# Softplus in a selective scan: max(raw, 0) + log(1 + e) as one VectorE instruction from PSUM, with two sums left on GpSimd

### What is the reference?

```python
DI, N, R, K = 384, 16, 12, 4
dts, Bs, Cs = (x_dbl[:, :, :R], x_dbl[:, :, R:R + N], x_dbl[:, :, R + N:])
delta = jax.nn.softplus(jnp.einsum('bkrl,kdr->bkdl', dts, dt_w) + dt_b[None, :, :, None])
A = -jnp.exp(A_logs)
# ssm_scan, per position t
h = jnp.exp(d_t[..., None] * A) * h + (d_t * u_t)[..., None] * B_t[:, :, None, :]
return (h, jnp.einsum('bkdn,bkn->bkd', h, C_t))
```

### What was edited?

ScalarE no longer makes max(raw, 0). VectorE makes max(raw, 0) + log(1 + e) in one instruction at the head of a body, out of PSUM, and GpSimd takes the rounding term from that; its third sum is gone. ScalarE makes |raw|, e, log(1 + e) and 1 + e of the next unit between the last four exponentials of a body, and (1 + e) - 1 in the next body. `raw` stays in its bank until VectorE has read it, and TensorE's waits follow. The first stage's softplus is recast in the same way, with other banks.

```diff
-        u_rs = sb("u_r", [128, 2, DT, UC])
+        u_s = sb("u_s", [128, DT, UC])
...
-        V0 = 4
+        V = [6, 4, 5]
...
                         if first and kh > 0:
-                            pe.wait_ge(u_relu, ONE + it * US + min(kh * BODIES + 1, US))
+                            pe.wait_ge(u_sum, ONE + it * US + min(kh * BODIES + 1, US))
                             pe.wait_ge(du_ready, gu)
                             turn(CB, kh, BODIES - 1)
                         elif not first and kh + 1 < KH:
-                            pe.wait_ge(u_relu, ONE + gu + 1)
+                            pe.wait_ge(u_sum, ONE + gu + 1)
                             pe.wait_ge(du_ready, gu)
                             turn(CB, kh + 1, i - 1)
                         if follows:
@@ -411,6 +411,7 @@
                         on_kh, on_i = (kh + 2, 0) if last else (kh + 1, i + 1)
                         if on_kh < KH:
                             pe.wait_ge(turn_ready, it * BODIES_L + BODIES + kh * BODIES + i)
+                            pe.wait_ge(u_sum, ONE + gu + 1)
                             unit(on_kh, on_i)
...
                     pe.wait_ge(v_du, (it + 1) * DT)
-                    pe.wait_ge(v_relu, (it + 1) * DT)
-                    pe.wait_ge(u_relu, ONE + it * US + 1)
                     pe.wait_ge(bt_ready, KP * (it + 1))
                     for c in range(TC):
-                        turn((Y0, Y0 + 1, Y0 + 2, CB)[c], 0, c)
+                        turn((Y0, Y0 + 1, Y0 + 2, V[1])[c], 0, c)
...
-                        nc.scalar.activation(v_e[:, d, :], ps[:, V0 + d, :], ACT.Abs).then_inc(v_abs, 1)
-                        nc.scalar.activation(v_r[:, d, :], ps[:, V0 + d, :], ACT.Relu).then_inc(v_relu, 1)
+                        nc.scalar.activation(v_e[:, d, :], ps[:, V[d], :], ACT.Abs).then_inc(v_abs, 1)
...
-                        def positive():
-                            nc.scalar.activation(u_r[:, :, :], raw, ACT.Relu).then_inc(u_relu, 1)
...
                         def logarithm():
+                            act.wait_ge(u_exp, gu + 1)
+                            act.wait_ge(u_sum, ONE + gu)
                             nc.scalar.activation(u_l[:, :, :], u_e[:, :, :], ACT.Ln, bias=one_t[:, :]).then_inc(u_ln, 1)
-                        return [absolute, positive, exponential, plus_one, minus_one, logarithm]
-
-
-                    for step in unit_steps(0, it * US)[:2]:
+                        return [absolute, exponential, logarithm, plus_one, minus_one]
+
+
+                    for step in unit_steps(0, it * US)[:4]:
...
                         between = {}
                         if kh + 1 < KH:
-                            between |= dict(zip(range(3, 7), unit_steps(i, gu)[2:]))
+                            between |= {3: unit_steps(i, gu)[4]}
                         if kh + 2 < KH or (kh + 2 == KH and not last):
-                            between |= dict(zip((10, 11), unit_steps(i + 1, gu + 1)[:2]))
+                            between |= dict(zip(range(8, 12), unit_steps(i + 1, gu + 1)[:4]))
...
+                    act.wait_ge(v_sum, it * DT + 1)
                     copy_b(0, it * BODIES_L)
...
+                        dve.wait_ge(v_ln, it * DT + d + 1)
+                        dve.scalar_tensor_tensor(out=v_r[:, d, :], in0=ps[:, V[d], :], scalar=0.0, in1=v_l[:, d, :],
+                                                 op0=ALU.max, op1=ALU.add).then_inc(v_sum, 1)
                         dve.wait_ge(v_step, it * DT + d + 1)
-                        dve.tensor_tensor(v_r[:, d, :], v_r[:, d, :], v_w[:, d, :], ALU.subtract).then_inc(v_sum, 1)
                         dve.wait_ge(v_sum, it * DT + d + 1)
-                        dve.wait_ge(v_ln, it * DT + d + 1)
-                        dve.tensor_tensor(delta(0)[:, d, :], v_r[:, d, :], v_l[:, d, :], ALU.add).then_inc(v_delta, 1)
+                        dve.tensor_tensor(delta(0)[:, d, :], v_r[:, d, :], v_w[:, d, :], ALU.subtract).then_inc(v_delta, 1)
...
+                            def positive_and_log():
+
+                                dve.wait_ge(u_ln, gu + 1)
+                                dve.wait_ge(delta_ready, FREE_U + gu)
+                                dve.scalar_tensor_tensor(out=u_s[:, :, :], in0=ps[:, CB, 0:DT * UC].rearrange("p (d c) -> p d c", d=DT),
+                                                         scalar=0.0, in1=u_l[:, :, :], op0=ALU.max, op1=ALU.add).then_inc(u_sum, 1)
+
+                            if kh + 1 < KH:
+                                positive_and_log()
                             times_b(0)
...
                     def unit_lost(parity, gu):
-                        u_e, u_r = u_es[:, parity, :, :], u_rs[:, parity, :, :]
 
                         pool.wait_ge(u_w0, gu + 1)
-                        pool.tensor_tensor(u_w[:, :, :], u_w[:, :, :], u_e[:, :, :], ALU.subtract).then_inc(u_lost, 1)
+                        pool.tensor_tensor(u_w[:, :, :], u_w[:, :, :], u_es[:, parity, :, :], ALU.subtract).then_inc(u_lost, 1)
+
+                    def unit_delta(kh, i, gu):
+
                         pool.wait_ge(u_lost, gu + 1)
-                        pool.wait_ge(u_relu, ONE + gu + 1)
-                        pool.tensor_tensor(u_r[:, :, :], u_r[:, :, :], u_w[:, :, :], ALU.subtract).then_inc(u_sum, 1)
-
-                    def unit_delta(kh, i, parity, gu):
-                        u_r = u_rs[:, parity, :, :]
-
-                        pool.wait_ge(u_sum, gu + 1)
-                        pool.wait_ge(u_ln, gu + 1)
-                        pool.tensor_tensor(delta(kh)[:, :, bass.ds(i * UC, UC)], u_r[:, :, :], u_l[:, :, :], ALU.add)\
+                        pool.wait_ge(u_sum, ONE + gu + 1)
+                        pool.tensor_tensor(delta(kh)[:, :, bass.ds(i * UC, UC)], u_s[:, :, :], u_w[:, :, :], ALU.subtract)\
                             .then_inc(delta_ready, 1)
```

More of the change, by code:

```diff
@@ L198, in build_program @@
         xd_summed = sem("xd_summed")
-        v_ready, v_abs, v_relu, v_exp, v_w1, v_ln = sem("v_ready"), sem("v_abs"), sem("v_relu"), sem("v_exp"), sem("v_w1"), sem("v_ln")
+        v_ready, v_abs, v_exp, v_w1, v_ln = sem("v_ready"), sem("v_abs"), sem("v_exp"), sem("v_w1"), sem("v_ln")
         v_step, v_sum, v_delta, v_du = sem("v_step"), sem("v_sum"), sem("v_delta"), sem("v_du")
@@ L208, in build_program @@
         y_evac, carry_saved = sem("y_evac"), sem("carry_saved")
-        u_ready, u_abs, u_relu, u_exp, u_w1, u_ln = sem("u_ready"), sem("u_abs"), sem("u_relu"), sem("u_exp"), sem("u_w1"), sem("u_ln")
+        u_ready, u_abs, u_exp, u_w1, u_ln = sem("u_ready"), sem("u_abs"), sem("u_exp"), sem("u_w1"), sem("u_ln")
         u_w0 = sem("u_w0")
@@ L352, in _ @@
                     for d in range(DT):
-                        pe.matmul(ps[:, V0 + d, :], dt_columns(0, d), x_rows(0, DTS, R + 1)[:, 0:HALF],
+                        pe.matmul(ps[:, V[d], :], dt_columns(0, d), x_rows(0, DTS, R + 1)[:, 0:HALF],
                                   start=True, stop=True).then_inc(v_ready, 1)
@@ L497, in _ @@
             act.sem_inc(xc_ready, ONE)
-            act.sem_inc(u_relu, ONE)
             def load_exp_and_log():
@@ L577, in unit_steps @@
                     def unit_steps(i, gu):
-                        u_e, u_r = u_es[:, i % 2, :, :], u_rs[:, i % 2, :, :]
+                        u_e = u_es[:, i % 2, :, :]
                         raw = ps[:, CB, 0:DT * UC].rearrange("p (d c) -> p d c", d=DT)
@@ L693, in _ @@
                     for c in range(TC):
-                        keep_turn((Y0, Y0 + 1, Y0 + 2, CB)[c], 0, c, it * BODIES_L + c)
+                        keep_turn((Y0, Y0 + 1, Y0 + 2, V[1])[c], 0, c, it * BODIES_L + c)
                     for kh in range(KH):
@@ L697, in _ @@
                             act.wait_ge(v_delta, (it + 1) * DT)
+                            act.wait_ge(turn_ready, it * BODIES_L + TC)
                             act.wait_ge(bt_ready, KP * (it + 1))
@@ L748, in _ @@
             dve.sem_inc(conv_tap, ONE)
+            dve.sem_inc(u_sum, ONE)
             dve.sem_inc(out_ready, ONE)
@@ L1045, in _ @@
                                     if nn == 1 and kh + 1 < KH:
-                                        unit_delta(kh + 1, i, parity, gu)
+                                        unit_delta(kh + 1, i, gu)
                                         unit_du(kh + 1, i, gu)
```

### Where does the old version spend its time?

One profiled execution on the slowest core, in us unless ns is written; L12 is line 12 of the kernel. 1 busy time (PEld: TensorE's weight loads), 2 busy tenths in 40 slices (PEclk: granted clock), 3 DMA queues, 4 the chain that ended last, 5 costly groups with the idle time before them and its releaser, 6 DMA issues.

```text
span 28393.0 us, 377928 instructions
## 1 busy us (share of the span) xinstructions
PE 24024.8 (85%) x77112; PEld 11738.0 (41%) x77112; DVE 22724.8 (80%) x19296; ACT 20405.6 (72%) x36044; POOL 20230.3 (71%) x10948
## 2 busy tenths in 40 slices
PE   8888888888888888888888888888888888888888
PEld 4444444444444444444444444444434444444443
DVE  8877777777887777877788777777778877777777
ACT  7777777777777777777677777777767777777776
POOL 7766677667777667766777767776777777667667
PEclk9999999999999999999999999999999999999999
DMA  2222222222222222222222222222222222222222
GB/s 80 70 69 69 69 69 69 69 69 65 80 70 69 69 69 69 70 69 68 65 80 70 69 69 69 70 69 69 69 66 79 70 69 69 69 69 69 69 68 64
DMA packets 1021174, 1983.04 MB, mean 70 GB/s; under 512 B 114832, under 2 KB 114960, under 8 KB 1014032
## 3 DMA queue, kind: packets, MB, share of 16 engines
q1 hardware_dynamic: 1019408, 1962.36, 22.2%
HBM read 1939.88 MB, written 22.02 MB: 69 GB/s over the span
## 4 chain that ended last, share of the span: by engine, by line
issue 24%; PE 23%; DVE 19%; POOL 19%; ACT 11%; POOLq 1%; DMA 1%; DVEq 1%; ACTq 0%; SPq 0%
POOL hb L1041 14%; PE ps L389 10%; DVE hb L864 10%; PE ps L305 7%; DVE y L810 4%; DVE hb L844 3%; ACT scaled L639 2%; ACT ps L668 2%; PE ps L382 2%; POOL work L1007 2%; ACT a_side L668 2%; POOL u_w L997 2%; ACT y L617 2%; PE ps L295 1%; PE ps L337 1%
## 5 line engine op out<-in xcount | busy, mean ns | idle before, releaser
L1041 POOL TENSOR_TENSOR hb<-hb,crep 128x1536 f32<-128x1536 f32 x4608 | 15883.4, 3454 | 1124.1 <-DVE hb L864 921.4
L389 PE MATMUL ps<-hb,cst 128*128 128x512 f32 x27648 | 13655.3, 632 | 2426.5 <-POOL hb L1041 1838.4
L389 PEld LDWEIGHTS ps<-hb,cst 128*128 128x128 f32 x27648 | 5129.9, 199 | 7978.7 <-issue 5513.6
L668 ACT ACTIVATE ps<-work,a_neg 128x512 f32<-128x512 f32 x6912 | 4710.7, 682 | 3156.1 <-DVE hb L864 2926.3
L639 ACT ACTIVATE scaled<-xnr,bt 128x384 f32<-128x384 f32 x9216 | 5437.4, 602 | 0.0
L864 DVE TENSOR_TENSOR_SCAN hb<-a_side,ps 128x512 f32<-128x512 f32 x3456 | 4013.5, 1203 | 1302.0 <-PE ps L382 1278.6
L1037 POOL COPY carry<-hb 128x3 f32 x2304 | 437.8, 190 | 6469.8 <-DVE hb L864 6469.8
L864 DVE TENSOR_TENSOR_SCAN hb<-a_side,carry,ps 128x512 f32<-128x512 f32 x3456 | 4215.9, 1261 | 787.1 <-PE ps L382 770.8
L668 ACT ACTIVATE a_side<-work,a_neg 128x512 f32<-128x512 f32 x6912 | 4746.2, 709 | 0.0
L382 PE MATMUL ps<-cst,scaled 128*128 128x128 f32 x27648 | 3966.1, 282 | 787.0 <-DVE hb L864 754.6
L382 PEld LDWEIGHTS ps<-cst,scaled 128*128 128x128 f32 x27648 | 3234.8, 144 | 2669.4 <-issue 1193.8
(11 more groups left out here) (120 smaller groups left out, 18931.0 us busy)
## 6 DMA issues: line engine op xcount, KB each, us to landing
crep<-rows_bc SPq DMA_DIRECT2D x4608, 256.0 KB, 3.1
brep<-rows_bc SPq DMA_DIRECT2D x2304, 256.0 KB, 3.2
wout<-w_out SPq DMA_DIRECT2D x36, 1641.0 KB, 7.0
wscan<-w_scan SPq DMA_DIRECT2D x36, 870.0 KB, 4.5
win<-w_in SPq DMA_DIRECT2D x36, 785.0 KB, 4.6
rows_bc<-xd SPq DMA_DIRECT2D x144, 128.0 KB, 2.0
x<-x_in SPq DMA_DIRECT2D x4, 768.0 KB, 5.7
out<-x SPq DMA_DIRECT2D x4, 768.0 KB, 4.3
```

Of the source, the lines that this page charges most:

```text
L389: mm = pe.matmul(ps[:, Y0 + d, :], ident, hb[:, m, d, :], start=start, stop=stop)
L668: nc.scalar.activation(to, delta(kh)[:, s % DT, :], ACT.Exp, scale=a_neg[:, bass.ds(k * N * DT + i * STEPS + s, 1)]).then_inc(exp_done, 1)
L1041: pool.tensor_tensor(hb[:, nn, :, :], hb[:, nn, :, :], spread_c(crep, nn), ALU.mult)\
```

### What were the times without the change?

| what | value |
|---|---|
| median of 3 runs | 28389.23 us |
| profiled execution | 28394.81 us, span 28393.0 us |
| busy PE, DVE, ACT, POOL | 24024.8, 22724.8, 20405.6, 20230.3 us |
| granted TensorE clock, mean | 0.941 |
| from one `delta` sum (L1007) to the next, stage 1, bodies 2 and 3 | 18.13 us |
| the same, stage 2, bodies 1 and 2 | 19.15 us |

### What happened to the run time?

The kernel needs nearly the same time, 0.36% less.

Over six runs each the changed kernel takes 28302.39 us (28285.54 to 28308.97) and the kernel before 28397.4 us (28361.56 to 28426.15): a ratio of 0.9964, 95% interval 0.9954 to 0.9974, so 95 us less. The way was forecast and the time lies inside the range, but the sum of the forecast had a gain of about 290 us.

What follows compares the result with a forecast made beforehand. Bound: a loop through GpSimd, TensorE and VectorE, with GpSimd's own work about as long. Gains of 490 and 43 us, less 119 and 120 us, net about 290 us: 28,100 us, between 27,880 and 28,430 us.

Steps and rivals of the forecast that it cites:

- the sum of the forecast: Scan bodies only: gains of 490 and 43 us, less 119 and another 120 us, net about 290 us.
- Even stages, 0.85 us per body: Even-stage bodies: GpSimd's removed sum ended after VectorE's scan 5; gain about 0.85 us in 576 bodies, 490 us.
- Odd stages, 0.1 us per body: Odd-stage bodies: GpSimd's removed sum ended just after VectorE's scan 5; gain 0.1 us in 432 bodies, 43 us.
- just fits: VectorE before scan 3: new instruction, estimated 0.6 us, fits idle time of 0.77 us (odd stages) or 2.25 us (even).
- First bodies, a loss of 0.55 us for ScalarE's moved Exp and Log: First bodies of stages 1 to 6: half of ScalarE's estimated 1.1 us charged, 216 x 0.55 = 119 us lost.
- The rival, that the new instruction finds no room and half of all units pay 0.6 us: VectorE lacks idle time, ScalarE falls behind, half of 1008 units pay 0.6 us: about 28,700 us; slower 0.18.

### Why the prediction had the way right and the size wrong

**What made the kernel faster.** GpSimd's third sum for a unit, a quarter of the next stage's `delta`, took 1.00 us and a 0.16 us wait, 1008 times a launch, between the states 0 and 1 of a body. In the later bodies of stages 2, 4 and 6 and of stage 0, where GpSimd also copies carries, it could end after VectorE's fifth scan and held up what came behind. Without it a body of stage 2 takes 18.43 us instead of 19.15, and GpSimd waits 0.37 us for that scan. The first seven of the eight stages of a scan, in which the change acts, lose 8.72 us per pass together, 314 us over 36 passes.

**The step that failed: the sum had no term for code that the change does not touch.** It ended with the bodies, a net of about 290 us, as if all else kept its time. The last stage of each scan, which makes no unit, grew by 2.60 us per pass and the stretch between two scans by 3.80 us (4.04 without the three at a change of image): 227 of the 314 us went back there, and 95 us were measured at the end. The cause of most of it is TensorE's granted clock. The same first body of the last stage takes 20.29 us where the clock stays at 2.4 GHz and 24.8 us where it falls to 1.2 GHz for part of it; 27 of 36 passes had the short one before, none after. When TensorE was given products to make in its pauses, the identity by itself with the results unused, in both kernels, the loss in these stretches shrank from 6.64 to 1.64 us per pass, and the gap between the kernels grew from 95 to 192 us. A fall came or stayed away after pauses of the same 2.85 and 3.2 us, so a reading of the pauses would not have told it.

**That 314 us lie near the forecast 290 us is in part luck.** The falls move inside the changed stages too. As measured, the second to fourth bodies of the four even stages gave only 4.47 us per pass (161 us over 36 passes), and the first bodies of stages 1 to 6, charged with a loss of 119 us, gave 5.28 us (190 us). With the products in the pauses these became 7.43 and 0.94 us, and the changed stages gave 266 us. What follows is judged on that pair.

**Even stages, 0.85 us per body: right in kind, too large.** The second to fourth bodies of the four even stages are 0.62 us shorter on average (7.43 us in 12 bodies, 267 us in all, against 367 forecast; the ends of the scan and of the sum that it was read from lie 0.97 us apart). Single bodies gain up to 1.94 us. What was not seen is that the second body of a stage gains nothing: in stage 4 it goes from 16.81 to 17.27 us.

**Odd stages, 0.1 us per body: nothing.** A steady body, the last of stage 1, takes 18.11 us against 18.12. The 0.77 us of idle time into which the new VectorE instruction "just fits" were those of the third body; the last had 0.38 us and the second none. It did fit in the third: it takes 0.53 us, the idle time is gone, and VectorE is busy for 17.97 of 18.12 us. It fits with nothing to spare, so where VectorE was the limit before, in the second body of each odd stage (busy for 17.50 of 17.65 us in stage 1), it costs its full pitch, 0.45 us from its start to the next product: 17.65 us become 18.11. The third bodies give 0.29 to 0.43 us back.

**First bodies, a loss of 0.55 us for ScalarE's moved Exp and Log: not there.** The first bodies of stages 1 to 6 are 0.16 us shorter on average (0.94 us in six). Only those of stage 0 (by 0.67 us) and stage 2 (by 0.34 us) are clearly longer.

**The rival, that the new instruction finds no room and half of all units pay 0.6 us,** came true only in second bodies, as above; the forecast of about 28,700 us was far off.

**What stays open.** Whether the clock falls in the last stage goes with the moment at which a pass arrives there. The trace's clock records change only at evenly spaced moments; in four traces of the kernel before all 91 short bodies begin 1.0 to 1.7 us after one (and four long ones), and in four of the changed kernel no pass arrives between 0.9 and 1.9 us after one; its only six short bodies begin at 1.9 to 2.1 us. Why the passes of each kernel settle on these few moments, and why the changed kernel's meet more falls in all three arrangements that were timed (without a delay, and with two and four additions per pass put into VectorE's work in both kernels: 6.64, 4.18 and 7.54 us per pass), is not shown. With the products in place 1.44 us per pass remain in the last stage, where all 36 first bodies of the changed kernel still have a fall (mean granted clock 0.92 in the one that was read, against 1.00 in one of the kernel before); products at more places were not tried.

### What carries over to other kernels?

In a kernel of many short, evenly loaded stages, compare two traces over the code that was not touched as well as over the code that was, and read the granted clock of each stretch beside its length: a gain of 314 us arrived here as 95. If equal pieces of work come in two lengths with two clocks, try products with unused results in TensorE's pauses before tuning the other engines further: here they were worth 1.7% to 2.0%, several times the change. An instruction that "just fits" into an engine's idle time costs its full pitch wherever that engine was the limit already: here 0.45 us in the second body of each odd stage.

### What did the runs show of the hardware that was not expected?

- A hundred products a pass with unused results, put into TensorE's pauses, would be expected to cost something; here they (84312 matrix instructions instead of 77112) shortened the launch by 488 us in the kernel before, and brought the changed one 679 us under the kernel before without them.
- Six products of 128x512 took 2.84 us at the full clock, and 4.54 and 5.48 us in a body with falls, behind pauses of the same length.
- Two additions of 0.55 us per pass on VectorE's path cost the changed kernel 10 us a launch (against an earlier measurement), and two more 125 us, where each pair's own time is 40 us (2 x 0.555 us x 36).
- The clock records change only at evenly spaced moments, and whether equal code met a fall went with where it began between them: in four traces of the kernel before all 91 first bodies of the last stage without a fall, and four of the 53 with one, began 1.0 to 1.7 us after such a moment.
